# A state sum by accumulating transposes instead of identity matmuls

**Profile.** How to read it: one execution, slowest core, us unless ns; L and a number is a source line. 1 busy time by engine, 2 the same in 40 slices (tenths; PEclk the granted TensorE clock), 3 DMA queues, 4 the chain that set the end, 5 groups by cost and what they waited for, 6 DMA issues and landing times.

```text
span 7778.2 us, 62520 instructions
## 1 busy us (share of the span) xinstructions
PE 6217.1 (80%) x22188; PEld 2673.4 (34%) x22188; DVE 4042.8 (52%) x7756; ACT 2602.4 (33%) x4084; POOL 954.5 (12%) x437
## 2 busy tenths in 40 slices
PE   5657878987886878897878688888788778789778
PEld 2242244142334243324233325323333423441423
DVE  5646554428644755525763665452665475553231
ACT  2313423343342433144324242324333234224313
POOL 2212200002200220101200120000220022010000
PEclk8766978897987897799878698879888779779968
DMA  1000001000001000100000000100000000010000
GB/s 63 0 15 14 1 16 28 14 3 16 13 4 28 1 3 13 40 1 6 13 13 15 16 1 15 26 16 3 15 8 6 18 13 1 16 28 14 16 14 2
DMA packets 54151, 106.55 MB, mean 14 GB/s; under 512 B 8000, under 2 KB 43072, under 8 KB 47296
## 3 DMA queue, kind: packets, MB, share of 16 engines
q1 hardware_dynamic: 53824, 102.39, 6.0%
HBM read 73.92 MB, written 28.44 MB: 13 GB/s over the span
## 4 chain that ended last, share of the span: by engine, by line
PE 57%; DVE 22%; issue 8%; ACT 5%; POOL 4%; DMA 3%; SPq 1%; DVEq 0%; POOLq 0%; ACTq 0%; PEldq 0%
PE bank L1384 15%; PE bank L1360 5%; PE bank L1529 5%; PE bank L1519 5%; DVE arena L1315 4%; PE bank L1302 4%; PE bank L664 3%; PE bank L904 3%; DVE arena L697 2%; PE bank L1247 2%; PE bank L914 2%; POOL arena L703 2%; DVE arena L692 1%; PE bank L1305 1%; PE bank L440 1%
## 5 line engine op out<-in xcount | busy, mean ns | idle before, releaser
L1384 PE MATMUL bank<-arena 128*9 128x512 f32 (+2 forms) x3072 | 1448.8, 556 | 0.0
L1424 ACT ACTIVATE arena<-bank 128x512 f32<-128x512 f32 (+3 forms) x1536 | 822.1, 544 | 1174.3 <-PE bank L1360 803.0
L1315 DVE TENSOR_REDUCE arena<-bank 128x1 f32<-128x512 f32 (+3 forms) x1536 | 858.1, 615 | 241.5 <-PE bank L1302 159.4
L1302 PE MATMUL bank<-arena 48*128 48x512 bf16 (+3 forms) x1536 | 633.9, 488 | 243.3 <-DVE arena L1315 186.8
L703 POOL TENSOR_TENSOR arena<-arena 128x1024 f32<-128x1024 f32 x256 | 603.7, 2358 | 1701.6 <-DVE arena L697 1699.4
L697 DVE TENSOR_TENSOR_SCAN arena<-arena 128x1024 f32<-128x1024 f32 x256 | 715.1, 2793 | 15.7 <-ACT arena L677 7.4
L1360 PE MATMUL bank<-arena 51*128 51x512 bf16 (+3 forms) x1536 | 562.0, 368 | 99.1 <-DMA arena<-maxima 52.7
L664 PE MATMUL bank<-arena,consts 128*128 128x512 f32 x1024 | 583.6, 701 | 63.7 <-POOL arena L703 63.6
L434 POOL TENSOR_TENSOR small<-small,mhalf 128x4 f32<-128x4 f32 x120 | 122.1, 1017 | 3937.0 <-DVE small L419 3936.0
L1519 PE MATMUL bank<-arena,weights 128*128 128x512 f32 x1024 | 533.5, 653 | 45.5 <-ACT arena L1538 45.5
L1360 PEld LDWEIGHTS bank<-arena 51*128 51x128 bf16 x1536 | 141.5, 93 | 1124.0 <-issue 936.2
(11 more groups left out here) (280 smaller groups left out, 7377.8 us busy)
## 6 DMA issues: line engine op xcount, KB each, us to landing
parts<-arena SPq DMA_DIRECT2D x128, 192.0 KB, 2.9
arena<-parts SPq DMA_DIRECT2D x128, 192.0 KB
arena<-parts SPq DMA_DIRECT2D x128, 128.0 KB
weights<-in_wts SPq DMA_DIRECT2D x1, 9213.0 KB, 28.1
arena<-in_tables SPq DMA_DIRECT2D x32, 256.0 KB, 2.9
arena<-parts SPq DMA_DIRECT2D x128, 64.0 KB
X<-in_x SPq DMA_DIRECT2D x8, 256.0 KB, 2.9
out<-X SPq DMA_DIRECT2D x8, 256.0 KB, 2.7
```

The costliest lines, as they stand in the source:

```text
L1302: last = pe.matmul(bank(s, qt)[:, 0:n], stacks(s, QS)[r, h // 2, qt * P:(qt + 1) * P], stacks(s, KS)[r, h // 2, 0:n], start=True, stop=not ...
L1315: v.tensor_reduce(minus_max(s)[:, qt, h:h + 1], bank(s, qt)[:, 0:n], AXX, ALU.max, negate=True).then_inc(c.drains(qt), 1)
L1384: pe.matmul(bank(s, b)[at:at + HD + 1, q0:T], vaug(s)[:, kt, h, :], prob(s, kt)[:, 0:T - q0], start=False, stop=True, skip_group_check=Tru ...
L1424: a.activation(prob(s, kt)[:, 0:n], bank(s, kt % 2)[:, 0:n], ACT.Exp, scale=SCORE_SCALE).then_inc(c.drains(kt % 2), 1)
```

**Starting point.**

| what | value |
|---|---|
| timed, median of 3 | 7789.32 us |
| span of the profiled execution, first to last instruction | 7778.2 us |
| mean granted TensorE clock | 0.826 |
| TensorE matmuls busy | 6217.1 us (80%) |
| TensorE weight loads busy | 2673.4 us (34%) |
| VectorE busy | 4042.8 us (52%) |
| ScalarE busy | 2602.4 us (33%) |
| GpSimd busy | 954.5 us (12%) |
| chain that ended last | TensorE 57%, VectorE 22%, issue 8%, ScalarE 5%, GpSimd 4%, DMA 3% |

**Reference program.**

```python
def step(h, inp):
    dAt, dBxt, ct = inp
    h = dAt * h + dBxt
    return (h, jnp.einsum('bdn,bn->bd', h, ct))      # sum over the 16 states
_, ys = lax.scan(step, h0, (dA, dBx, Cm))            # laid out with time first
y = ys.transpose(1, 0, 2) + xp * Dp
y = y * jax.nn.silu(z)
return res + y @ W_out + b_out
```

**Patch.**

`sum_states` no longer multiplies by the identity. It takes each of the eight blocks of 128 channels by 128 tokens of a state's product as stationary operand and transposes it against the identity, in fp32, accumulating over the 16 states. The sum then stands as tokens by channels. At the end of a direction ScalarE copies both banks to SBUF, eight more transposes turn the sum back to channels by tokens in the same banks, and VectorE goes on as before. `mamba_out` has three sections instead of two, and its entry in LENGTH goes from (6, 3) to (5, 3, 3).

```diff
-    "mamba_out": {"summed": 1, "gated": 1, "bank0": 1, "bank2": 1, "bank3": 1},
+    "mamba_out": {"summed": 1, "gated": 1, "bank0": 1, "bank2": 2, "bank3": 2},
...
-    "mamba_out": (6, 3)
+    "mamba_out": (5, 3, 3)
...
         def sum_states(c, s, n, back):
             pe.wait_ge(c.sem("state_c"), c.past("state_c", back - 1))
-            for h in range(2):
-                if n == 0:
-                    pe.wait_ge(c.drained(2 + h), c.fill_before(2 + h))
-                last = pe.matmul(bank(s, 2 + h)[:, :], I, BX(s, n)[:, h, :], start=n == 0, stop=n == NS - 1)
-                if n == NS - 1:
-                    last.then_inc(c.fills(2 + h), 1)
+            for t in range(NT):
+                if n == 0 and t % 2 == 0:
+                    pe.wait_ge(c.drained(2 + t // 2), c.fill_before(2 + t // 2))
+                for h in range(2):
+                    at = (t % 2) * DI + h * P
+                    last = pe.matmul(bank(s, 2 + t // 2)[:, at:at + P], BX(s, n)[:, h, t * P:(t + 1) * P], I, is_transpose=True,
+                                     start=n == 0 and t % 2 == 0 and h == 0, stop=n == NS - 1, skip_group_check=True)
+                if n == NS - 1 and t % 2 == 1:
+                    last.then_inc(c.fills(2 + t // 2), 1)
             if n < NS - 1:
                 last.then_inc(c.raises("summed"), 1)
...
+        YT = RING
         def mamba_out_t(c, s, d):
             sum_states(c, s, NS - 2, 2)
             sum_states(c, s, NS - 1, 1)
+            yield
+            for h in range(2):
+                pe.wait_ge(c.drained(2 + h), c.fill(2 + h))
+            for h in range(2):
+                for t in range(NT):
+                    last = pe.matmul(bank(s, 2 + h)[:, t * P:(t + 1) * P], ar(s, YT + t * DI + h * P, P), I, is_transpose=True,
+                                     start=True, stop=True)
+                last.then_inc(c.fills(2 + h), 1)
             yield
...
+        def mamba_out_s(c, s, d):
+            for k in range(2):
+                a.wait_ge(c.filled(2 + k), c.fill(2 + k))
+                a.copy(ar(s, YT + k * 2 * DI, 2 * DI), bank(s, 2 + k)[:, :]).then_inc(c.drains(2 + k), 1)
...
         def mamba_out_v(c, s, d):
+            yield
             y = ar(s, DELTA, 1024)
             for h in range(2):
-                v.wait_ge(c.filled(2 + h), c.fill(2 + h))
+                v.wait_ge(c.filled(2 + h), c.fill(2 + h, 1))
...
-            v.wait_ge(c.drained(3), c.fill(3))
+            v.wait_ge(c.drained(3), c.fill(3, 1))
```

More of the change, by code:

```diff
@@ L138 @@
 LENGTH = {
-    "load": 2, "norm": (2.5, 3), "mamba_in": (2.5, 4), "mamba_dir": (11, 9, 8), "scan_first": (1.5, 1.5), "scan": (1.5, 1.5), "mamba_out": (6, 3), "combine": (4, 4),
+    "load": 2, "norm": (2.5, 3), "mamba_in": (2.5, 4), "mamba_dir": (11, 9, 8), "scan_first": (1.5, 1.5), "scan": (1.5, 1.5), "mamba_out": (5, 3, 3), "combine": (4, 4),
     "moe0_in": (19, 9, 6), "moe0_first": 4, "moe0": (2, 2), "moe0_out": (3.5, 7), "linear": (9, 4, 4), "project": (2, 3), "ret_in": (11, 6), "stack": (7, 7),
@@ L1617, in network @@
                   "mamba_out": mamba_out_t, "combine": combine_t}
-        SCALAR = {"norm": norm_s, "mamba_in": mamba_in_s, "mamba_dir": mamba_dir_s, "scan": scan_s, "scan_first": scan_s, "combine": combine_s}
+        SCALAR = {"norm": norm_s, "mamba_in": mamba_in_s, "mamba_dir": mamba_dir_s, "scan": scan_s, "scan_first": scan_s, "mamba_out": mamba_out_s, "combine": combine_s}
         VECTOR.update({"moe0_in": moe0_in_v, "moe0": moe0_v, "moe0_first": moe0_v, "moe0_out": moe0_out_v})
```

**Effect.** New time over old: 1.013, so slower.

The changed kernel takes 7888.86 us (median of 4, 7875.69 to 7909.41) against 7787.98 us before, a ratio of 1.013 with a 95% interval of 1.0111 to 1.015. It is 101 us slower, where 46 us faster was forecast.

A forecast was written before the change was run, and what follows sets the result against it. TensorE's queue beside the other slot's attention or expert matmuls, otherwise the scan itself, was taken to pace scan steps. 7789 - 105 + 15 + 43 gave about 7742 us, between 7660 and 7815.

The forecast's parts named there:

- The new section lengths shift the interleave a little: At the direction ends: the changed section lengths were said to move the slots' interleave slightly; no time in the sum.
- The sum of one state by eight accumulating transposes: In the scan: eight transposes take about 1.0 us (full clock) and 2.0 us (half), a cut of about 45%.
- 105 us were to come back: State sum in the scan: of about 233 us lying on the path, about 105 us were to be saved.
- 15 us for the next limit and a lower clock: Taken off the 105 us saving: part falls to the scan on VectorE or is lost to a lower clock.
- The work added at the direction ends: At 16 direction ends: two ScalarE copies and eight transposes, about 2.7 us each end, about 43 us added.
- TensorE waiting or working for the end alone: At each direction end: for about 2.7 us the in-order TensorE mostly waits or works for this alone.
- the strongest way to a slower kernel: Scan stretches: less TensorE work drops the clock to half, other slot's matmuls double; about 7840 us; slower overall given 0.19.
- The share of 3%: Identity matmuls of the state sum: about 3% of the chain that ended last, so about 233 us on the path.

**Why the prediction was wrong.**

The main cause of the 101 us is the entry of the direction end (the section after each scan) in the table of lengths that fixes how the two sequences on the core interleave. It went from 9 to 11 units a direction, 4 units a sequence out of about 1,130 (the sections of a sequence added up), and the two sequences now meet at other places. With this number alone changed in the old kernel (6, 3 to 6, 5, no other instruction) the time was 7871.37 us against 7782.16 us, 1.0116 (1.0098 to 1.0135). With the change kept whole and the length put back to nine (5, 3, 1) it was 7812.99 us against 7788.23 us, 1.0032 (1.0021 to 1.0044). So the shift is about 76 to 89 us of 101.

Point by point:

- "The new section lengths shift the interleave a little." This is the step that failed. It was given no time in the sum, and with the new length alone the kernel took 89 us more. Where it acts can be read: in the stretch in which one sequence goes from attention to experts and the other ends and a new one is loaded, TensorE stood idle 30.8 us instead of 20.0 us. Three waits for chains of short steps of other engines went from 2.5, 0.2 and 1.9 us to 6.3, 5.5 and 4.9 us, and were just as long in the changed kernel; with its length put back to nine they were 2.5, 0.2 and 1.2 us. For the second of them the reason can be read: 32 matmuls of the other sequence that stood in the order ahead of it, and covered the chain, no longer do. In the third, VectorE waited 5.5 us for the load of the new sequence, against 0.6 us before. This stretch took 14 to 20 us longer in each of the four passes, and the stretch before it gave 7 to 10 us of that back. While one sequence is in the second direction's scan and the other in attention, the shift alone cost another 9 to 14 us a pass; in the first of them the clock was 0.86 instead of 0.94. In the changed kernel that stretch differs by only -3 to 4 us, and part of its loss lies in other stretches. Why the clock falls there under one order and not under the other stays open.
- The sum of one state by eight accumulating transposes was to take about 1.0 us at the full and 2.0 us at the half clock for eight blocks. That was right: 1.03 and 1.97 us, and over the kernel the sum was busy for 378.9 us instead of 583.6 us.
- Of the freed time 105 us were to come back, less 15 us for the next limit and a lower clock. This term was mis-sized: with the new sum alone, no work added at the direction ends and the old lengths, the kernel took 7781.27 us against 7782.16 us, 0.999 (0.9977 to 1.0003). The 15 us were about 100. The mean granted clock fell from 0.826 to 0.793; the sum lost 196 us of busy time, TensorE as a whole only 84 us. With every block transposed twice, so that the sum was busy for 584.1 us again, the clock was back at 0.823 and the time at 7790.38 us, 1.0004 (0.999 to 1.0018). One set of transposes or two, the time is the same. VectorE's scan, the limit that the 15 us named beside the clock, took a median of 3.42 us instead of 2.51 us with the new sum alone; where a scan runs alone on the core VectorE was busy 69.30 us of 70 before and 69.24 us with the new sum, so nothing could come back there. How much the clock took and how much VectorE was not separated. Where the new lengths and the ends were in place the new sum gave 21 us (7888.86 us against 7909.88 us with the old sum), not clear of the noise.
- The work added at the direction ends, two copies and eight transposes back, was put at 43 us. It measured 38.5 us with the old sum and 26 to 33 us with the new one, so the size was about right. The picture behind it, TensorE waiting or working for the end alone, is not what the trace shows: at the end read there the copies were done at 769.95 us and the transposes back came at 776.22 us, with matmuls of the other sequence between, while VectorE waited 12.04 us. By what path the ends cost their time is not shown.
- The clock was named as the strongest way to a slower kernel, with about 7840 us. The clock did fall, but that did not make the kernel slower: with the new sum alone, at a mean clock of 0.793, it took what it took before. That the result lies nearer to 7840 us than to the forecast is not this mechanism's doing.

The sum as measured: 89 us for the shift, 38.5 us for the ends, 21 us back from the new sum, 107 us against the 101 us measured directly. These are differences along one chain of kernels, so they have to add up; the 6 us left over are those between the two measurements of the kernel before (7782.16 and 7787.98 us).

The share of 3% that the old sum held of the chain that ended last was read as time that could come back. That chain runs through whichever work ended last at each step, and when one piece gets shorter, another takes its place. With the new sum alone TensorE's share of the chain went from 57% to 54%, while VectorE's went from 22% to 23%, GpSimd's from 4% to 5% and that of issue from 8% to 9%, in the same time.

The Trainium skill, page "TensorE: Matmul & The Clock Gate", section "Part 1: The HAM clock gate", says that the throttled state is the default and that activity releases it. The traces agree: in the first scan (105 to 175 us), which runs alone on the core, the granted clock went from 0.82 to 0.50 when the sum was made shorter, and to 0.77 when its transposes were doubled. The same page, section "Part 4: PE-mode transpose", says that the full clock does not engage for transposes, which do not count as busy in the same way; the times it gives there are for bf16. Here the measurement differs, and decides for fp32: doubled transposes held 0.77 in that scan, where ordinary fp32 matmuls on the same blocks held 0.80.

**What to carry to other kernels.**

In a kernel whose engines run in a fixed, interleaved order, the numbers that set the order are part of every change: a new section needs its own entry, but the total should be kept, or the kernel before should be timed with the new total first, with nothing else changed. Before counting freed TensorE time as a gain, ask whether the engine's clock is held up by that very work: look at the granted clock of a stretch where it is alone (0.82 before, 0.50 after, at the same length of a step here). Ask too which engine sets the pace in that stretch: here VectorE was busy about 69 of 70 us, whatever TensorE did.

**What the runs showed of the hardware.**

- In a scan that runs alone on the core (105 to 175 us), TensorE dropped to the half clock, 1.2 GHz, when the state sum was made shorter: 47.62 us busy of 70 us at a clock of 0.82 became 43.25 us busy at 0.50. The busy time barely fell since the shorter work ran at half the clock.
- Doubled fp32 transposes brought the clock in that scan back to 0.77 and cost no time that shows: the kernel's ratio to before was 0.999 with one set and 1.0004 with two, with intervals that overlap.
- The same VectorE scan of 128x1024 took 2.29 us where the trace shows no GpSimd instruction beside it, and up to 3.45 us where one ran; its median went from 2.51 to 3.42 us when the state sum got shorter.
- An fp32 transpose of a 128x128 block is one TensorE instruction (2048 in the kernel) where an ordinary fp32 matmul on it is two (4096); eight transposes take 1.03 us at the full clock and 1.97 us at the half, as estimated from transposes in other places.
